# Early-fusion layer with routed experts: down weights in two transfers, the last batch's rows scattered behind block 3's results, one rank a step later

## The diff under test

The down weights come in two transfers: experts 3 to 7, whose place is that of the split's work buffers and free space, as soon as all parts are stored; experts 0 to 2 when the attention weights are used. The last batch's rows are scattered after block 3's results and the weight load behind them, no longer ahead of block 3's results. In the last attention batch the rank of batch 6 goes from the end of pair step 4 to step 5, behind the head pair's product; VectorE reads it there behind its copy of that product, and its head counts move to the end of step 5.

```diff
+            def load_down(experts):
+                sp.dma_start(wd[:, experts.start * FT:experts.stop * FT, :].bitcast(F32).rearrange("p (e f) d -> p e (f d)", f=FT),
+                             down_parts[experts].rearrange("e p c -> p e c")).then_inc(s_down, 16)
+
+            sp.wait_ge(s_parts, 32 * E)
+            load_down(slice(3, E))
             sp.wait_ge(w_done, 1)
-            sp.wait_ge(s_parts, 32 * E)
-            sp.dma_start(wd[:].bitcast(F32).rearrange("p (e f) d -> p e (f d)", e=E), down_parts.rearrange("e p c -> p e c")).then_inc(s_down, 16)
+            load_down(slice(0, 3))
@@ GpSimd
             for n in range(1, 4):
                 weights_next(n)
-                if n == 3:
-                    scatter_rows(B - 1)
-                    weights_next(4)
                 scatter_next(n, (n - 1) // 2, n % 2)
+            weights_next(4)
+            scatter_rows(B - 1)
             scatter_next(4, 1, 0)
@@ TensorE, batch
                     pair_made = ring.mark()
+                    if route and not more and p == 5:
+                        route_rank(b, b - 1, total=True)
...
-                    elif p == 4:
-                        if route and not more:
-                            route_rank(b, b - 1, total=True)
@@ TensorE, blocks
-            pe.wait_ge(s_down, 16)
+            pe.wait_ge(s_down, 32)
@@ VectorE, batch
                         pair_copied(b, p - 1 if p else NPAIR - 1)
+                    if route and not more and p == 5:
+                        route_slots(b, r, total=True)
...
                         if route and not more:
                             route_masks(r)
                             route_weights(r)
-                            route_slots(b, r, total=True)
-                            head_counts()
                     elif p == 5:
...
                         if not more:
+                            head_counts()
                             head_experts()
```

More of the change, by code:

```diff
@@ L1029, in batch @@
                         seen.passed()
+                    if route and not more and p == 5:
+                        seen.passed()
                     if made:
@@ L1058, in batch @@
                             gap_exp(b - 1)
-                            seen.passed()
                     elif p == 5:
```

## The computation

```python
h = tokenize(x)                        # three patch levels, interpolated and fused: (8, 256, 192)
h = concatenate([h, txt], axis=1)      # (8, 384, 192)
h = h + attention(layernorm(h))        # 12 heads of 64
# experts: E = 8, hidden F = 768, top 2 of 8
xf = layernorm(h).reshape(-1, 192)     # 3072 tokens
topk_vals, topk_idx = top_k(xf @ Wr.T, 2)
weights = softmax(topk_vals)
hid = gelu(einsum('th,efh->etf', xf, Wi) + bi)
y = einsum('etf,ehf->eth', hid, Wo) + bo
out = h + sum_over_k(weights[t, k] * y[topk_idx[t, k], t])
```

## The kernel as it stood

| what | before |
|---|---|
| median of 3 runs | 901.4 us (899.72 to 902.83) |
| profiled execution, its time / its span | 901.2 us / 899.5 us |
| PE busy, share of the span | 794.9 us, 88% |
| DVE, ACT, POOL busy | 609.0, 516.4, 357.4 us |
| `wd<-down_parts`: issue, size, time to landing | at 596.45 us, 9216.0 KB, 27.1 us |
| last parts of the expert weights: store issued (`down_parts`) | at 567.50 us, median landing of 8 such 6.6 us |
| scatter of batch 6's rows: six issues | 611.84 to 619.21 us |
| first rows of a block in use by TensorE | at 633.60 us, after 7.48 us idle |
| scatter of the last batch's rows: six issues | 677.30 to 684.83 us |
| issue of block 3's results (the two after them) | 685.72 to 689.19 us |

### One profiled run, no edit

The page is one execution under the profiler, slowest core; times in us unless marked ns, Lnnn a source line. Parts: engine busy times, 40 slices in busy tenths (PEclk is TensorE's granted clock), DMA queues, the critical chain, the costliest instruction groups (busy, mean ns, idle before and its releaser), DMA issues.

```text
span 899.5 us, 18954 instructions
## 1 busy us (share of the span) xinstructions
PE 794.9 (88%) x5456; PEld 654.2 (73%) x5457; DVE 609.0 (68%) x1619; ACT 516.4 (57%) x1373; POOL 357.4 (40%) x399
## 2 busy tenths in 40 slices
PE   2657999999999999999999999996798699999994
PEld 1346667767777767777766767764798699999993
DVE  0367786787787787787787788774366466666663
ACT  1324776676576576577477477471565355555551
POOL 6751322325324324424423423423154555555554
PEclk9978999999999999999999999999799899999997
DMA  5536000401400400400400401249878788888882
GB/s 150 127 69 223 4 1 1 167 2 36 166 0 35 166 0 35 166 0 35 166 0 35 166 0 36 106 175 373 272 166 269 189 218 213 225 217 225 218 221 40
DMA packets 46996, 110.58 MB, mean 123 GB/s; under 512 B 6577, under 2 KB 34066, under 8 KB 39442
## 3 DMA queue, kind: packets, MB, share of 16 engines
q0 software_dynamic: 17248, 51.38, 21.2%
q1 hardware_dynamic: 29714, 58.79, 20.4%
HBM read 74.27 MB, written 36.05 MB: 123 GB/s over the span
## 4 chain that ended last, share of the span: by engine, by line
PE 58%; DVE 13%; issue 10%; ACT 7%; POOL 6%; DMA 4%; DVEq 0%; POOLq 0%; SPq 0%; ACTq 0%
PE bank L868 11%; PE bank L698 8%; PE sbank L678 8%; PE sbank L881 6%; PE bank L666 6%; PE bank L706 5%; PE bank L657 4%; ACT pr L987 4%; PE bank L689 4%; POOL g L448 4%; DVE pr L1426 3%; PE sbank L882 3%; DVE nmax L1412 3%; DVE kT L1245 2%; PE bank L856 1%
## 5 line engine op out<-in xcount | busy, mean ns | idle before, releaser
L498 POOL TENSOR_SCALAR pr<-pr,rinv 128x384 f32<-128x384 f32 x96 | 124.4, 1307 | 304.4 <-DVE rinv L1416 290.8
L987 ACT ACTIVATE pr<-sbank,nmax 128x384 f32<-128x384 f32 x288 | 165.4, 586 | 68.8 <-DVE nmax L1412 68.6
L527 POOL DMA_INDIRECT out<-yv,dst x62 | 99.2, 1600 | 116.9 <-DVE yv L1595 85.3
L1412 DVE TENSOR_REDUCE nmax<-sbank 128x2 f32<-128x768 f32 x144 | 133.4, 953 | 16.9 <-PE sbank L678 11.9
L1099 ACT ACTIVATE hg<-bank,bi_t 128x256 f32<-128x256 f32 x186 | 77.8, 476 | 93.9 <-PE bank L868 93.9
L689 PE MATMUL bank<-ident,pr 128*128 128x128 f32 x864 | 112.5, 276 | 18.7 <-DVE kT L1245 18.0
L868 PE MATMUL bank<-xT,wu 128*128 128x256 f32 x930 | 118.1, 286 | 7.7 <-DMA wu<-up_parts 6.8
L868 PEld LDWEIGHTS bank<-xT,wu 128*128 128x128 f32 x930 | 112.6, 194 | 12.5 <-issue 10.0
L689 PEld LDWEIGHTS bank<-ident,pr 128*128 128x128 f32 x864 | 96.2, 140 | 32.4 <-DVE kT L1245 28.8
L1579 DVE TENSOR_TENSOR hT<-hg,hT 128x512 fp32r<-128x512 f32 x93 | 61.4, 690 | 76.8 <-ACT hT L1104 76.8
L666 PE MATMUL bank<-xb,wq 128*128 128x384 f32 x480 | 110.8, 362 | 1.6 <-DVE xb L1229 1.3
(11 more groups left out here) (208 smaller groups left out, 1150.4 us busy)
## 6 DMA issues: line engine op xcount, KB each, us to landing
wu<-up_parts POOLq DMA_DIRECT2D x32, 1152.0 KB, 6.9
up_parts<-up SPq DMA_DIRECT2D x8, 1152.0 KB, 4.2
down_parts<-down SPq DMA_DIRECT2D x8, 1152.0 KB, 6.6
wd<-down_parts SPq DMA_DIRECT2D x1, 9216.0 KB, 27.1
xr<-routed_rows SPq DMA_DIRECT2D x32, 258.0 KB, 3.0
down<-in_WoT SPq DMA_DIRECT2D x8, 576.0 KB, 5.5
up<-in_WiT SPq DMA_DIRECT2D x8, 384.0 KB, 3.5
raw_last<-in_WiT SPq DMA_DIRECT2D x16, 192.0 KB, 3.9
```

The source lines that it names most:

```text
L498: pool.tensor_scalar(pr[p % 2][:, hd, 0, :], pr[p % 2][:, hd, 0, :], rinv[:, p % 2, 0, hd:hd + 1], None, ALU.mult).then_inc(p_norm, 1)
L987: act.activation(pr[p % 2][:, hd, m, :], sbank[:, half + hd, 0:SEQ], ACT.Exp, bias=nmax[:, p % 2, m, hd:hd + 1], accum_out=rsum[:, p % 2, ...
L1412: dve.tensor_reduce(nmax[:, p % 2, m, :], sbank[:, half:half + 2, 0:SEQ], AX_X, ALU.max, negate=True).then_inc(s_max, 1)
```

## Expected

TensorE was taken to set the time in attention and the expert blocks; 2 us gained at the hand-over and 6 to 7 us in the blocks, together 8 to 9 us, gave 893.0 us, range 888.0 to 898.5.

## Measured

About level: a run takes 0.33% less time than it did.

The changed kernel takes 898.21 us (median of 9 runs, 895.37 to 900.39), the kernel before beside it 901.29 us (9 runs, 899.55 to 902.83): ratio 0.9967, 95% interval 0.9951 to 0.9983, about 3 us faster. The forecast was 893.0 us, 888.0 to 898.5. The profiled execution of the changed kernel took 899.36 us, its span 897.7 us, so against the span before (899.5 us) it shows 1.8 us of the 3.

A forecast was written before the change was run, and what follows sets the result against it.

The forecast's parts named there:

- The hand-over from attention to the blocks: Last attention batch to first block: scatter lands 2 to 3 us sooner, slots perhaps 1 us later; net 2 us gained.
- 6 to 7 us are gained: Blocks around the last batch's row scatter: scattering behind block 3's results removes most of 8.5 us idle, 2 us clock.
- 3 us of stall: Blocks: the moved scatters still push block 4's results and the load after them back, to about 702 us.
- The way to the other side: Stall moves in full to block 4's results; later rank delays slots, scatter, first block by 3 us: 904 us; slower 0.04.
- same and slower together: Whole kernel: chances of a time within 0.3% (0.08) and of a slower one (0.04).

## Afterwards

### Why the prediction was wrong

The main cause of the measured 3 us is the earlier transfer of the down weights, which brought the first block forward by 2.94 us. The 6 to 7 us expected in the blocks didn't come, because a new wait took the place of the old one: 9.07 us for rows that stand behind padding, eight transfers by which SyncE writes 256 padding rows behind each expert's last routed row, on the queue of the blocks' row loads and in the stretch to which the row scatter was moved. The 898.21 us lie just inside the predicted range, but the gain is little more than a third of the one predicted.

The parts of the change measured so: the earlier transfer alone, in the kernel before, gave 898.86 us, 0.997 of the time (0.9958 to 0.9981); with the later rank too, but the scatter order of before, 898.21 us, 0.996 (0.9946 to 0.9974); the whole change 898.21 us, 0.9967 (0.9951 to 0.9983). The new place of the last batch's row scatter, alone in the kernel before, gave 900.22 us, 0.999 (0.9972 to 1.0009): no gain clear of noise.

- **The hand-over from attention to the blocks: right, and a little small.** The prediction took 2 us: the scatter of batch 6's rows lands 2 to 3 us sooner once the 9216 KB transfer no longer runs beside it, the slots come 1 us later, the load of the first block's rows gains little. The trace shows the scatter's last piece down from 5.70 to 3.02 us, the row load from 8.33 to 7.42 us and the scatter 0.63 us later; the first block's transposes start 2.94 us earlier (630.66 against 633.60 us). The 5760 KB transfer was issued at 574.01 us and landed in 17.5 us, the 3456 KB one in 11.3 us, about 608 us, ahead of the scatter at 612.47. How the gain divides between transfer and rank the profiles don't resolve.

- **"6 to 7 us are gained" in the blocks: this step failed.** The prediction took 10.5 us of idle time and lost clock around the scatter, left 3 us of stall (which makes 7.5, of which it counted 6 to 7), and had the weight load behind block 4's results land at about 702 us. That load did land at about 702.2 us, but it was not the last thing TensorE waited for: the load of block 8's rows stood in no term of the sum. The prediction asked what would wait behind the row scatters on GpSimd's queue (block 4's results, the weights behind them: 3 us of stall left) and not what shares the DMA engines with them from SyncE's queue. In the changed kernel eight padding transfers of 258 KB are issued from 678.48 to 687.93 us, while GpSimd scatters the rows from 680.62 to 688.22 us, and block 8's rows, issued behind the padding at 689.12 us, take 12.69 us to land (before 5.4 us). TensorE waits 9.07 us for them (before 1.24) and goes on at the lower of its two clock levels, 1.2 GHz (granted clock 0.50 from 701.8 to 705.0 us; four transposes in 1.12 us, in the next block 0.60), and block 8's hidden product starts at 708.05 us, before at 708.18 us. The stage had begun 2.94 us earlier, so up to there it had lost all of that again; only the slow product of before (5.71 us, now 3.62) was won back.

- **The padding is shown to be the cost.** With the routed array filled with padding rows during attention and no padding transfers beside the blocks, the changed kernel takes 892.40 us, 0.9899 (0.988 to 0.9918). Block 8's rows are then in time, landing 3.0 us after their issue, and its product starts at 698.63 us after 3.31 us of waiting for its weights. Stall and time are those of the prediction, but that doesn't confirm its sum: here the weights land at about 698.4 us and not 702, and what the kernel before would gain by losing its padding wasn't measured.

- **Place on the queue or traffic: the runs point to both, without measuring their shares.** With the padding issued behind block 9's rows instead, block 8's rows land in 3.7 us beside the same row scatters and their transposes start on time (692.68 us). But block 9's weights then take 10.0 us to land (6.2 to 7.5 us without padding), TensorE waits 2.57 us for them and 4.37 us for block 10's rows, and the time is 899.84 us. On each DMA engine a queue's descriptors are taken in order, says the Trainium skill ("DMA: Bandwidth & Descriptors", section "Queues, rings and completion order"). The trace fits that: 12.69 us for a load of 258 KB behind eight transfers of that size on its queue, 3.7 us with them behind it, and 3.1 us at the median of all such loads. The Trainium skill's same page, section "Issuing engines are not separate DMA queues", has transfers of all issuing engines run on the same 16 DMA engines and interleave. The trace fits that too: block 8's weights, which GpSimd loads, took 10.7 us to landing in the changed kernel and 7.5 us in the one without padding.

- **The way to the other side was named, but priced too low.** The prediction had the stall move in full from block 3's results to block 4's, with 904 us. It did move nearly in full, though to block 8's rows, and the hand-over's gain stood (898.21 us). A wait that moves should have had more weight than 12 in 100 for same and slower together.

Open: whether the row scatter's new place gains something of its own once the padding is gone; a kernel with the old place and no padding wasn't run. Why the wait for block 8's rows differs so much between runs (9.07 us in one profile, 4.19 in that of the reordered scatter alone) wasn't settled either.

### What to carry to other kernels

When a burst of transfers is moved, list everything that every queue issues in the stretch it moves to, with sizes and who waits for what stands behind it; here the next wait was on a queue that the change doesn't touch. A large load that only waits for part of its space can be worth splitting (here most of 3 us), so that the part with free space runs while the DMA engines idle. Transfers whose content is known early, like padding, belong in such an idle stretch and not beside the loads of the critical stage: moved there, the changed kernel went from 898.21 to 892.40 us.

### What the runs showed of the hardware

- The DMA engines show as busy at very different rates. From 676 to 702 us of the changed kernel, in 40 slices of 0.65 us (busy tenths, then GB/s):

```profile
DMA  1005799999799989999999999999999999987331
GB/s 25 0 0 84 140 272 285 249 268 294 140 244 271 263 274 366 383 391 370 378 365 365 292 229 295 238 253 178 178 193 286 292 364 377 414 326 284 142 134 52
```

With row scatters, padding and result scatters in flight they are 90% busy or more in 28 slices, in 18 of these at 140 to 295 GB/s; the down weights, with little beside them, ran at 402 to 433 GB/s in most of theirs (slices of 1.4 us, 570 to 625 us).

- TensorE's clock after a long wait: in the changed kernel the four transposes after 9.07 us of idling took 1.12 us, against 0.60 in the next block, and the first down products after them 0.57 us against 0.36 three microseconds later; the granted clock was 0.80 in that stretch and 1.00 in the next. From 701.8 to 705.0 us it was 0.50, the lower of its two levels, 1.2 GHz instead of 2.4. After the shorter wait of 3.31 us in the kernel without padding beside the blocks the hidden product still took 5.08 us instead of 3.68, at a granted clock of 0.72 from 698.6 to 704.0 us.

- A fill of 26832 KB from DRAM to DRAM beside attention brought the DMA traffic to 320 GB/s from 80 to 160 us and left TensorE as busy as before (74.36 of 80 us against 74.38); it cost time where GpSimd waited for it at the start of batch 1 (907.27 us), and none showed once that wait was moved (first block at 630.22 us, 630.66 without the fill).
